# Moving the loads of q and the split of three v blocks in the opening of the attention stage

### What does this kernel compute?

```python
h = tok(x)                               # path signature (depth 4) of 64 series, 63 steps each, @ W.T + b
h = h + attn(layernorm(h))               # h: (64, 63, 128)
h = h + ffn(layernorm(h))                # top-1 of 8 experts (I = 512) plus a shared GELU expert

# attn, on b=64, t=63, f=128, H=8, DK=16
q = bn(x @ Wq + bq).reshape(b, H, DK, t)
k = softmax((x @ Wk + bk).reshape(b, 1, DK, t), axis=-1)
v = bn(x @ Wv + bv).reshape(b, 1, DK, t)
lam_c = einsum('bukt,buvt->bkv', k, v)
Yc = einsum('bhkt,bkv->bhvt', q, lam_c)
lam_p = relu(conv3x3(v, Wpos, padding=1))
Yp = einsum('bhkt,bkvt->bhvt', q, lam_p)
out = (Yc + Yp) transposed to tokens @ Wout + bout
```

### What was edited?

SyncE loads q of group 0 behind the first v store, that of group 1 behind the arrival of group 0's convolution inputs, and those of groups 2 and 3 behind the loads of group 1's inputs; ScalarE's queue issues none of them any more. SyncE stores v's block 1 behind all of these. VectorE splits v's blocks 1 to 3 in step 0 behind the products of group 0 and no longer ahead of the first step. GpSimd builds the first LC ahead of group 1's QN, and the second LC ahead of its own part of the split.

```diff
--- before.py
+++ after.py
@@ -1002,7 +1002,6 @@
             sp.dma_start(VR[:, 0, 0:S], by_row[0][:, 0]).then_inc(v0_in, 16)
             sp.dma_start(KR, by_row[1]).then_inc(k_in, 16)
             sp.dma_start(VR[:, 1:G8, 0:S], by_row[0][:, 1:G8]).then_inc(v_in, 16)
-            load_q(sp, 0)
             sp.wait_ge(bnr_ready, 1)
             sp.dma_start(pat_q.rearrange("c r f -> (c r) f").rearrange("(p r) f -> p r f", r=2),
                          BNR[:].unsqueeze(1).broadcast_to([64, 2, F])).then_inc(pat, 16)
@@ -1011,16 +1010,20 @@
                 sp.dma_start(v_pad[8 * q:8 * q + 8, 1:DK + 1], VC[:, q].rearrange("p c s -> p (c s)").bitcast(f32)).then_inc(done, 16)
             sp.wait_ge(v_ready, 2)
             store_v(0, v0_stored)
+            load_q(sp, 0)
             sp.wait_ge(pat, 16)
             sp.dma_start(PQ[:], bass.AP(pat_q.tensor, 0, [[S, 128], [64 * F, 2], [1, S]])).then_inc(pat, 16)
             sp.wait_ge(v0_stored, 16)
             load_im(sp, 0, (0,))
-            sp.wait_ge(v_ready, 4)
             for q in range(2):
                 sp.wait_ge(im_in[0][q], 64)
-            store_v(1, v1_stored)
+            load_q(sp, 1)
             load_im(sp, 1)
             load_h(0)
+            for g in range(2, QB):
+                load_q(sp, g)
+            sp.wait_ge(v_ready, 4)
+            store_v(1, v1_stored)
             sp.wait_ge(v1_stored, 16)
             load_im(sp, 2)
             for q in (2, 3):
@@ -1076,21 +1079,21 @@
                 w, f, g = (k + 1) % 2, k - 2, k - 1
                 if k % 2 and on((k - 3) // 2, 0, NM):
                     pool.wait_ge(run_ready, 2 * ((k - 3) // 2) + 3)
+                if k == 0:
+                    spread_out(0)
                 if on(k + 1, 0, NG):
                     pool.wait_ge(q_in[(k + 1) % QB], 16 * ((k + 1) // QB + 1))
                     wait_from_one(pool, p_ready, 4 * k)
                     wait_from_one(pool, yc_done, k)
                     L.link(pool.tensor_tensor(QN[:, w, :, 0:S], QR[:, (k + 1) % QB], PQ[:, 0:1].broadcast_to([128, GB, S]), ALU.mult))
                     pool.tensor_tensor(QN[:, w, :, 0:S], QN[:, w, :, 0:S], PQ[:, 1:2].broadcast_to([128, GB, S]), ALU.add).then_inc(qn_ready, 1)
-                if k == 0:
-                    spread_out(0)
                 if on(k, 1, NG - 1):
                     spread_out(k + 1)
                 if k == 0:
+                    spread_out(1)
                     pool.wait_ge(v_ready, 5)
                     gs = slice(4, G8)
                     pool.tensor_tensor(VC[:, gs, 3:6], three_shifts(gs), VC[:, gs, 0:3].bitcast(f32), ALU.subtract).then_inc(v_ready, 1)
-                    spread_out(1)
                 if on(k - 4, 0, NG):
                     scatter(k - 4, 0)
                     scatter(k - 4, 1)
@@ -1107,8 +1110,6 @@
             act.wait_ge(rep_done, 2)
             act.activation(BNR[:], PS[6][0:64, 0:128], ACT.Copy).then_inc(bnr_ready, 1)
             act.activation(probe[:, 0:1], eps[0:1], ACT.Exp)
-            for g in range(1, QB):
-                load_q(act, g)
             act.wait_ge(ks_ready, 1)
             act.activation(KS, KS, ACT.Exp).then_inc(exp_done, 1)
             act.wait_ge(v0_stored, 16)
@@ -1226,8 +1227,6 @@
             L.link(dve.tensor_reduce(ksum[:], KS, AX.X, ALU.add))
             L.link(dve.reciprocal(krec[:], ksum[:]))
             dve.tensor_tensor(KS, KS, krec[:].unsqueeze(2).broadcast_to([128, G8, S]), ALU.mult).then_inc(w18_k_ready, 1)
-            dve.wait_ge(vn_ready, 2)
-            split(slice(1, 4), 1)
             L.link(dve.memset(CB[:, :, 0:3], 0.0))
             dve.tensor_copy(CB[:, 0, 3], K[0:TOK, K_RUN:K_RUN + E]).then_inc(run_ready, 1)
             L.link(dve.memset(ones_e[:], 1.0))
@@ -1336,6 +1335,9 @@
                 if on(k, 0, NG):
                     wait_from_one(dve, sum_done, 2 * k)
                     products(k, 1)
+                if k == 0:
+                    dve.wait_ge(vn_ready, 2)
+                    split(slice(1, 4), 1)
                 if g == NG - 1:
                     on_dve.x_low(dve, 0)
                 if on(f, 0, NG):
```

### What did one profiled run look like?

The page is one execution under the profiler, slowest core; times in us unless marked ns, Lnnn a source line. Parts: engine busy times, 40 slices in busy tenths (PEclk is TensorE's granted clock), DMA queues, the critical chain, the costliest instruction groups (busy, mean ns, idle before and its releaser), DMA issues. The chain is left out here.

```text
span 601.8 us, 14164 instructions
## 1 busy us (share of the span) xinstructions
PE 570.4 (95%) x4372; PEld 472.3 (78%) x4372; DVE 452.7 (75%) x1248; ACT 253.4 (42%) x658; POOL 250.4 (42%) x268
## 2 busy tenths in 40 slices
PE   2899999999999999999989999999999899999993
PEld 0678887888888888888666788888888788888882
DVE  6789989889999999997675488888899464444441
ACT  3533232323333333332134356656656645555541
POOL 3634332325544555441034255555662433333332
PEclk9999999999999999999999699999999999999997
DMA  8404455366655666544656444543321422222210
GB/s 289 64 2 133 138 179 179 111 200 209 212 181 175 185 208 210 184 140 153 190 113 164 100 108 104 127 115 95 93 55 37 116 61 83 75 64 68 63 33 2
DMA packets 108758, 75.50 MB, mean 125 GB/s; under 512 B 48112, under 2 KB 103063, under 8 KB 108704
## 3 DMA queue, kind: packets, MB, share of 16 engines
q1 hardware_dynamic: 103212, 68.00, 39.5%
q0 software_dynamic: 3296, 6.27, 3.3%
q10 hardware_dynamic: 2196, 0.53, 0.5%
HBM read 25.99 MB, written 49.33 MB: 125 GB/s over the span
## 5 line engine op out<-in xcount | busy, mean ns | idle before, releaser
L557 DVE SCALAR_TENSOR_TENSOR Z<-PSC,Vt,Z 126x128 f32<-126x128 f32 x224 | 78.6, 351 | 8.6 <-PE PSC L687 0.8
L1240 DVE SCALAR_TENSOR_TENSOR P<-PSC,QN 128x1024 f32<-128x1024 f32 x64 | 75.2, 1217 | 12.4 <-PE PSC L1410 12.3
L687 PE MATMUL PSC<-Wh,Ah 128*126 128x512 f32 x256 | 78.1, 427 | 0.2 <-ACT AT L429 0.2
L687 PE MATMUL PSC<-Wl,Ah 128*126 128x512 f32 x256 | 70.2, 395 | 0.5 <-DVE Wl L523 0.5
L687 PE MATMUL PSC<-Wh,Al 128*126 128x512 f32 x256 | 70.3, 396 | 0.0
L343 POOL TENSOR_TENSOR INCl<-INC,INCh 126x512 fp32r<-126x512 f32 x31 | 39.8, 1283 | 71.3 <-ACT INCh L421 71.3
L790 POOL DMA_INDIRECT out_h<-LC,KVH x39 | 37.9, 971 | 70.5 <-DVE LC L829 67.4
L847 PE MATMUL PSC<-W1h,IM 128*128 x156 | 58.7, 416 | 1.2 <-issue 1.2
L687 PEld LDWEIGHTS PSC<-Wl,Ah 128*126 128x126 f32 x256 | 47.7, 187 | 12.9 <-issue 0.9
L687 PEld LDWEIGHTS PSC<-Wh,Al 128*126 128x126 f32 x256 | 48.2, 188 | 12.1
L462 ACT ACTIVATE XT<-PS 128x126 f32<-128x126 f32 x32 | 8.8, 276 | 102.4 <-PE PS L734 102.4
(11 more groups left out here) (226 smaller groups left out, 1309.9 us busy)
## 6 DMA issues: line engine op xcount, KB each, us to landing
routed<-nobody SPq DMA_DIRECT2D x30, 1170.0 KB, 5.2
KVH<-routed SPq DMA_DIRECT2D x39, 130.0 KB, 2.1
IM<-v_pad SPq DMA_DIRECT2D x124, 36.0 KB
WRW<-in_w SPq DMA_DIRECT2D x16, 256.0 KB, 3.2
R<-h_rows SPq DMA_DIRECT2D x16, 129.9 KB
W1l<-in_wsig SPq DMA_DIRECT2D x4, 512.0 KB, 9.3
W<-in_w SPq DMA_DIRECT2D x8, 256.0 KB, 3.4
q_raw<-QS SPq DMA_DIRECT2D x32, 63.0 KB
```

Source lines behind the costliest of these rows:

```text
L557: ins = dve.scalar_tensor_tensor(Z[:, u], psU[h][:, d], sc, Z[:, u], ALU.mult, ALU.add)
L687: ins = pe.matmul(out, a, w, start=(n == 0), stop=(n == len(turn) - 1))
L1240: dve.scalar_tensor_tensor(P[:, b], psC[u], 0.0, QN[:, g % 2, b:b + 1].broadcast_to([128, DK, SP]), ALU.max, ALU.mult).then_inc(p_ready, 1)
```

### How long did it take before?

| what | value |
|---|---|
| time, three runs | 601.43 us (599.09 to 602.57) |
| profiled execution: its own time, its span | 603.59 us, 601.8 us |
| TensorE matmuls, busy | 570.4 us (95%) |
| VectorE, ScalarE, GpSimd, busy | 75%, 42%, 42% |
| granted clock, slice of 331 to 346 us, in tenths of full speed | 6 (the slices beside it: 9) |
| line 1418, 32 matmuls at 324.23 us and at 329.86 us | 1.01 us, 1.87 us on the chain |
| line 1432, 12 matmuls at 338.50 us and at 349.22 us | 2.86 us, 1.58 us on the chain |
| line 1410, 8 matmuls at 328.70 us and at 335.48 us, at 356.77 us | 1.15 us, 1.16 us, 0.67 us on the chain |
| store of v's block 0, issued at 305.30 us | 4.32 us on the chain |
| last load of IM for group 0, issued at 310.75 us | 3.30 us on the chain |

### What was expected?

The attention stage's opening, a chain of waits across all engines, was taken to pass its gains and losses to the end. A 2.45 us delay less 0.85 us gained, plus 0.6 us for the clock, gave 603.6 us, range 600.6 to 607.4 us.

### Did it help?

Slower: a run takes 0.71% more time than it did.

The kernel became slower: 604.38 us (median of 16 runs, 600.81 to 611.05) beside 600.30 us of the kernel before (16 runs, 596.66 to 603.71). The ratio is 1.0071, 95% interval 1.0047 to 1.0096. Ratios here leave out a few executions that ran clearly longer at a lower clock, which the medians hold.

A forecast was written before the change was run, and what follows sets the result against it.

The forecast's parts named there:

- The main cause: Ahead of `spread(1)`: the late split delays ScalarE's copy of blocks 4 to 7 and the lambda copy; TensorE idles 2.45 us longer.
- within 0.5%: Whole kernel: the class of outcomes with time changed by at most 0.5%, chance 0.55; slower by more had 0.38.
- The gain at the first convolution: Opening of the attention stage: TensorE's 0.84 us wait before its turn of v vanishes, first convolution about 0.85 us earlier.
- the v store: Opening of the attention stage: the first store of v, 4.32 us, may shrink by some 2 us.
- the program order that the forecast named: Ahead of the first convolution: TensorE's turns of v and k and filler matmuls limit the gain to about 0.85 us.
- The delay of `spread(1)`: `spread(1)` moves from 321.70 to 324.15 us by the old clock, 2.45 us; less 0.85 us gained, 1.6 us net.
- The clock: Behind the longer gap: the low granted clock, seen at 331 to 346 us, may begin earlier; 0.6 us allowed.
- The later inputs: Group 2: later stores and inputs should still arrive before their convolution at 335.41 us; no loss counted.
- The fear on the other side: Attention stage: new timing avoids the low clock, visible cost about 4 us; kernel ends at 599.0 us.

### Why was the prediction right, and where its terms were not?

The main cause, as forecast: the late split held up ScalarE, and TensorE had to wait for it. ScalarE awaits the split of blocks 1 to 3 before it copies blocks 4 to 7, and only then copies the second lambda block, which TensorE needs for `spread(1)`. TensorE waited 1.40 us there, where it had run without a break. With the split alone put back the kernel took 599.69 us, 0.9975 of the time before, and with the split left late but ScalarE's lambda copy moved ahead of it 600.99 us, 0.9997. With q's loads put back and the split left late it stayed at 605.22 us, 1.0074. The changed kernel itself stood at 604.38 us beside 600.30 us, 1.0071.

The direction and the range (600.6 to 607.4 us) held. The size held less well: the forecast was 2.2 us over the earlier median of 601.43 us, and the difference measured was 4.1 us. The likeliest class had been "within 0.5%", and the time rose by 0.7%. Three terms were off, and the errors cancelled in part: the delay was shorter and the clock cost more than allowed.

The gain at the first convolution, forecast as 0.85 us, was 0.53 us. The wait for v did vanish, and TensorE's turn of v came 0.91 us earlier behind the stage's first matmul. But the v store only shrank from 4.32 to 3.80 us, not by some 2 us, and the load of the shifted rows behind it took 3.31 us, as before (3.30 us). On the chain of the changed kernel:

```profile
304.04 3.80 DMA v_pad<-KV
...
308.97 3.31 DMA IM<-v_pad
```

So TensorE, with its fillers done, waited for that load (0.46 us ahead of the matmul), and the program order that the forecast named was not the limit. It had not been the only one before either: there the load landed at 314.05 us, as the fillers ended at 314.04 us, so with the load unchanged the convolution could gain no more than the store did. This is one trace of each kernel; in the three others with q's loads moved, the first convolution came 0.38, 0.40 and 0.71 us earlier than before.

The delay of `spread(1)`, forecast as 2.45 us less that gain, 1.6 us net, was 0.93 us: the two operations of the split took 0.55 and 0.76 us in their new place, where the forecast had put their 2.05 us of before, and the copies behind them followed with next to no handover.

The clock was the term most under-sized: 0.6 us had been allowed. The forecast took the 1.87 us of 32 matmuls at 329.86 us for a part of the slice of 331 to 346 us, but the clock had fallen ahead of that slice, at about 328.7 us. In the traces it was low for about 17 us in place of about 13.5 us, from the first two matmuls behind the gap on. Of the 2.04 us that the changed kernel lost in its trace up to the second `up`, 0.93 us were the chain's and so about 1.1 us the clock's; but the trace of the kernel before had a lower mean clock (0.983) than most runs of that kernel. The runs give the size. The mean granted clock of an execution had a median of 0.980 in 15 runs of the changed kernel and of 0.986 in 28 runs of the kernel before; 0.006 of 602 us is an estimate of 3.6 us of full-speed time lost. At equal clock little is left: with 0.988 or 0.989 the changed kernel took 600.81, 601.17 and 601.41 us, and the kernel before 599.62 to 600.74 us in six runs, about 1 us less, which is the size of the chain's 0.93 us. The other kernels fit: the median of the mean granted clock was 0.982 with q's loads put back, 0.986 with the lambda copy moved ahead and 0.9885 with the split put back. Filling the gap with five matmuls whose result nobody uses, with `spread(1)` as late as in the changed kernel, brought the clock to 0.985 and the time to 602.66 us, 1.0039 of before (1.0005 to 1.0073): the direction that the clock asks for, though this interval overlaps that of the changed kernel, so the split of the 4.1 us into about 3 us of clock and 1 us of chain stays an estimate.

The Trainium skill, on its page "TensorE: Matmul & The Clock Gate", Part 1, writes that "the default state is throttled, and activity releases the throttle". This pair of traces agrees: in the changed kernel the granted clock went from 1.00 to 0.50 within a stretch of 4 us in which TensorE was busy for 2.62 us, where the kernel before, busy for 4.00 us in that stretch, kept 1.00. A gap does not always bring the clock down, as the stretches near 470 us below show.

The later inputs that the forecast saw arrive in time did so: with the split and the stores as late as in the change, but `spread(1)` freed, no loss showed (0.9997, 0.9963 to 1.0032). The fear on the other side, a timing that avoids the low clock, did not come true.

### What carries over to other kernels?

Before an operation is moved off one engine's path, look at who waits for it and what stands behind that wait in the other engine's program order: here a copy that nobody needed early stood ahead of one that TensorE did. In an opening where the clock already falls, as here at about 328.7 us, price a new gap of a microsecond by the matmuls that follow at half speed as well as by the gap. One trace shows one outcome of the clock, so compare the mean granted clock over many runs before a difference of half a per cent is explained.

### What did the runs show that was not expected?

The low clock varies between executions of one kernel. Among 28 runs of the kernel before, the mean granted clock lay between 0.979 and 0.995 and the time between 597.02 and 605.49 us, the shorter times at the higher clocks. In one place the same gap had two outcomes: near the end of the attention stage TensorE is busy for 2.17 of 4 us in both kernels below, and behind it the clock stayed at 1.00 in the changed kernel and fell with the split put back. First the changed kernel, then that with the split put back. The columns are the stretch and its length, the busy time (and count) of TensorE's matmuls, its weight loads, VectorE, ScalarE and GpSimd, the granted clock, the DMA share and GB/s:

```profile
470.00:474.00 4.00, 2.17 (x20) 1.98 (x19) 1.92 (x9) 3.83 (x7) 0.57 (x1) 1.00 0.43 120
474.00:478.00 4.00, 3.27 (x22) 2.79 (x21) 2.30 (x10) 1.26 (x6) 1.22 (x2) 1.00 0.53 132
```

```profile
466.00:470.00 4.00, 2.17 (x17) 1.98 (x17) 1.92 (x9) 3.94 (x9) 0.00 (x0) 0.93 0.50 130
470.00:474.00 4.00, 4.00 (x15) 3.41 (x15) 2.37 (x10) 0.54 (x3) 1.11 (x2) 0.50 0.45 109
```

What decides it was not found.

The split's two operations took 1.04 and 0.97 us before and 0.55 and 0.76 us after, on the same data. Before, GpSimd normalized q beside them; after, it was idle from 318.66 to 320.99 us. In the timeline of before:

```profile
310.43 0.82 POOL L1083 TENSOR_TENSOR QN<-QR,PQ 128x252 f32<-128x252 f32 x1 [7.76 <-DMA PQ<-pat_q]
311.33 0.73 POOL L1084 TENSOR_TENSOR QN<-QN,PQ 128x252 f32<-128x252 f32 x1
312.01 1.19 POOL L1083 TENSOR_TENSOR QN<-QR,PQ 128x252 f32<-128x252 f32 x1
```

The Trainium skill, on its page "GPSIMD Engine Reference", section 8, states that GpSimd shares its SBUF interfaces with VectorE and that some VectorE instructions contend there. The rows fit this only in part: with the split put back, the first operation took 0.55 us although GpSimd worked beside it for 0.36 us, and the second took 0.92 us. The cause is left open.
